# A graph and expert kernel whose front, the loading of one matrix and the place of one transposition are rearranged

### What is the reference?

```python
q2 = (x @ wq.T + bq) @ wiq.T + biq          # k2 and v2 in the same way
scores = q2 @ k2.T / 8 + mask               # mask.at[src, dst].set(w[edge_type - 1])
x = x + softmax(scores) @ v2 @ wo.T + bo
for e in range(8):                          # D = 1024, H = 2736
    h = silu(xs @ Wg[e] + bg[e]) * (xs @ W1[e] + b1[e])
    out = out + we[:, e:e + 1] * (h @ W2[e] + b2[e])
h = ln(x) @ W.T + b                         # the second graph layer: gcn_w, gcn_b
out = segment_sum(norm[:, None] * h[col], row)
```

### What does the change do?

- W of the second layer is no longer loaded and transposed in stage 1. Each expert loads one eighth of it (512 KB, in four transfers), VectorE transposes it, and GpSimd copies it to its place.
- TensorE transposes both halves of wo directly behind the sixth product and ahead of the probabilities; the copies stay on ScalarE.
- The key of each edge is spread over the partitions by GpSimd from an int16 row (partition_broadcast) and read by VectorE from SBUF. Before, TensorE did this with 24 matmuls into PSUM.
- The second half of wq comes in four pieces like the first, and TensorE waits for a piece at a time. Only one piece (before: two) is transposed in the middle of the first layer norm. VectorE takes both halves of the transposed x.
- Centroids and b2 are loaded later, the centroids' transposition moves to side work 8, and VectorE's side works come one transposition earlier.
- TensorE runs 32 matmuls on the identity ahead of its first work; the nine places of the units are renumbered, so that the first ones lie in the slots freed first.

```diff
-    LOAD_ORDER = [LQ, LIQ, LK, LIK, LV, LIV, LG, LO]
-    SECOND = (LIQ, LIK, LIV, LO)
+    LOAD_ORDER = [LQ, LIQ, LK, LIK, LV, LIV, LO]
+    HALVES = 2 * len(LOAD_ORDER)
+    SECOND = (LIQ, LIK, LIV)
...
-    add_groups("x0", 2)
+            TGROUPS.append(((name, k), first if first in ("a", "v") else "va"[(first + k) % 2]))
+
+    add_groups("x0", 2, "v")
     add_groups("cols", 1, "a")
     add_groups("edges", 1, "a")
-    add_groups("probs", 4)
+    add_groups("cen", 1, "a")
     for hf in range(2):
         add_groups(("w", LO, hf), KD, "a")
+    add_groups("probs", 4)
     add_groups("q", 2)
     TINDEX = {name: i for i, (name, _) in enumerate(TGROUPS)}
     TB = 4
+    WARM = 32
...
-            for g in range(PIECES):
+            for g in range(2 * PIECES):
                 for q in LOW_QUADRANTS:
-                    dst, src = quadrant_pieces(0, q)[g]
+                    dst, src = quadrant_pieces(g // PIECES, q)[g % PIECES]
                     sp.dma_start(dst, src).then_inc(s_piece[g], 16)
-            for i in range(1, HALVES):
+            for i in range(2, HALVES):
...
+                        sp.wait_ge(s_lgt, e + 1)
+                        for q in range(Q):
+                            sp.dma_start(lg_raw[B * q:B * (q + 1), :].rearrange("p (o i) -> p o i", i=QF),
+                                         gcn_w[bass.ds(e * P, P), q * QF:(q + 1) * QF]
+                                         .rearrange("(o b) i -> b o i", b=B)).then_inc(s_lg, 16)
...
-                nc.gpsimd.dma_start(cen, centroid).then_inc(s_rows, 16)
-                nc.gpsimd.dma_start(etw, etw_in.partition_broadcast(N)).then_inc(s_small, 16)
+                nc.gpsimd.dma_start(etw, etw_in.partition_broadcast(N)).then_inc(s_etw, 16)
+
+            def spread_keys():
+
+                pool.wait_ge(s_key16, 1)
+                nc.gpsimd.dma_start(key_row.rearrange("a (c j) -> a c j", j=P), key16).then_inc(s_krow, 16)
+                pool.wait_ge(s_krow, 16)
+                nc.gpsimd.partition_broadcast(keys.rearrange("p c j -> p (c j)").bitcast(F32), key_row.bitcast(F32),
+                                              channels=P).then_inc(s_keys, 1)
+                pool.wait_ge(s_keys, 1)
+
+            def late_loads():
+                nc.gpsimd.dma_start(cen, centroid).then_inc(s_cen, 16)
...
+            spread_keys()
...
+            def place_gcn(e):
+                pool.wait_ge(s_lgt, e + 2)
+                nc.gpsimd.tensor_copy(wt[:, :, e * P:(e + 1) * P], lg_turned.rearrange("p (k i) -> p k i", k=KD)
+                                      ).then_inc(s_lgc, 1)
...
+            take_weights(LO, 0)
+            take_weights(LO, 1)
...
-            norm(0, ln, True, lambda: (first_piece(0), first_piece(1)))
-            take(("x0", 0), aT[:, 0:HC, :], chunks(tbank[0][:, 0:HC * N]))
+            norm(0, ln, True, lambda: first_piece(0))
+            first_piece(1)
+            for hf in range(2):
+                take(("x0", hf), aT[:, hf * HC:(hf + 1) * HC, :], chunks(tbank[hf][:, 0:HC * N]))
...
-                dve.wait_ge(s_s, S_KEY + j + 1)
+                dve.wait_ge(s_keys, 1)
                 if j:
-                    dve.wait_ge(s_sd, S_KEY + j)
+                    dve.wait_ge(s_dup, j)
                 for c in range(4):
-                    last = (nc.vector.scalar_tensor_tensor(
-                        junk[:, c, :], sbank[(S_KEY + j) % 2][:, c * P:(c + 1) * P], eT[:, 3, 4 * j + c:4 * j + c + 1], tri,
-                        ALU.is_equal, ALU.mult, accum_out=dup[:, 4 * j + c:4 * j + c + 1]))
-                last.then_inc(s_sd, 1)
+                    k = 4 * j + c
+                    last = nc.vector.scalar_tensor_tensor(junk[:, c, :], keys[:, k, :], eT[:, 3, k:k + 1], tri,
+                                                          ALU.is_equal, ALU.mult, accum_out=dup[:, k:k + 1])
+                last.then_inc(s_dup, 1)
...
+            edge_rows()
+            for g in range(PIECES, 2 * PIECES):
+                first_piece(g)
             dve.wait_ge(s_const, 6)
             nc.vector.tensor_copy(ones_r[:, :], ones[:, 0:N])
-            edge_rows()
-            transpose_weights(1)
-            small_rows()
+            type_weights()
             transpose_weights(2)
+            edge_codes()
             transpose_weights(3)
+            side_work(0)
             transpose_weights(4)
-            edge_codes()
-            side_work(0)
+            side_work(1)
             transpose_weights(5)
-            side_work(1)
+            side_work(2)
             transpose_weights(6)
-            side_work(2)
+            side_work(3)
             transpose_weights(7)
-            side_work(3)
+            side_work(4)
             transpose_weights(8)
-            side_work(4)
+            side_work(5)
             transpose_weights(9)
-            side_work(5)
+            side_work(6)
             transpose_weights(10)
-            side_work(6)
+            centroid_squares()
...
-            transpose_weights(half_index(LG, 0))
             for j in range(4):
                 name = ("probs", j)
                 if taken(TINDEX[name])[0] == "v":
                     take(name, PT[:, 4 * j:4 * j + 4, :], chunks(tbank[TINDEX[name] % TB][0:N, 0:4 * N]))
-            transpose_weights(half_index(LG, 1))
...
+            def transpose_gcn(e):
+
+                dve.wait_ge(s_lg, 16 * Q * e + 16 * Q)
+                dve.wait_ge(s_lgc, e + 1)
+                nc.vector.transpose(lg_turned.rearrange("p (k o b) -> p k o b", k=KD, b=B),
+                                    lg_raw.rearrange("p (o k a) -> p k o a", k=KD, a=B)).then_inc(s_lgt, 1)
...
+            pe.wait_ge(s_pool, 2)
+            for i in range(WARM):
+
+                nc.tensor.matmul(sbank[1][:, 0:P], ident[:, :], ident[:, :], start=True, stop=True)
...
-            def spread_keys(j):
-
-                b = side(S_KEY + j)
-                for c in range(4):
-                    last = nc.tensor.matmul(b[:, c * P:(c + 1) * P], spread(ident[0:EC, 4 * j + c:4 * j + c + 1], P), e_row[:, 3, :],
-                                            start=True, stop=True)
-                last.then_inc(s_s, 1)
...
+            transpose_weights(LO, 0)
+            transpose_weights(LO, 1)
             pe.wait_ge(s_prob, 1)
             for j in range(4):
                 b = open_bank(("probs", j))
                 for i in range(4):
                     last = nc.tensor.transpose(b[0:N, i * N:(i + 1) * N], S[:, 4 * j + i, :], ident[0:N, 0:N])
                 last.then_inc(s_t, 1)
-            transpose_weights(LO, 0)
             for j in range(4):
                 wait_taken(pe, ("probs", j))
             pe.wait_ge(s_od, 2 * LIV + 2)
...
                     last = nc.tensor.matmul(b[DH * (h % 2):DH * (h % 2 + 1), (h // 2 % 4) * N:(h // 2 % 4 + 1) * N],
                                             v2[:, h * DH:(h + 1) * DH], PT[:, h, :], start=True, stop=True)
                 last.then_inc(s_s, 1)
-            transpose_weights(LO, 1)
             pe.wait_ge(s_sd, S_PV + 2)
-            for k in range(KD - TB, KD):
...
```

More of the change, by code:

```diff
@@ L40, in gnn_moe_gcn_int8_kernel @@
     UNIT, UNITS = SLOT // 2, 4
+    PLACES = [4, 5, 6, 7, 0, 1, 2, 3, 8]
+    assert len(PLACES) == RAW
     GROUPS = [range(0, 8), range(8, 16), range(16, 22)]
@@ L142, in carve @@
         def carve(rows, n, dt=F32, place="arena"):
-            words = n if dt != BF16 else -(-n // 2)
+            words = n if dt not in (BF16, I16) else -(-n // 2)
             v = places[place][0:rows, at[place]:at[place] + words]
@@ L179, in gnn_moe_gcn_int8_kernel @@
         vec_rows = carve(C_CEN, P)
+        keys = chunked(carve(P, EC * P, I16, "ring"), P)
+        key_row = carve(1, EC * P, I16, "ring")
+        at["ring"] -= EC * P // 2
         cen = carve(NE, D, place="ring")
-        sq = carve(NE, D, place="ring")
+        sq = v2[0:NE, :]
         at["arena"] = max(end, at["arena"])
@@ L219, in gnn_moe_gcn_int8_kernel @@
             w_hi.append(expert_buffer(f"w_hi{u}", [UNIT], F32R))
-        ex_at[0] = 0
-        for r in range(RAW):
+        for r, place in enumerate(PLACES):
+            ex_at[0] = place * UNIT * 4
             w_lo.append(expert_buffer(f"w_lo{r}", [UNIT], F32R))
@@ L234, in gnn_moe_gcn_int8_kernel @@
         row_sum = ring[0:1, 0, 0:N]
+        lg_raw = ring[:, WT2_SLOT, UNIT:UNIT + D]
+        lg_turned = ring[:, WT2_SLOT, UNIT + D:SLOT]
         qf = ring[0:N, 4, 0:D]
@@ L256, in gnn_moe_gcn_int8_kernel @@
         s_raw = [sem(f"s_part{r}") for r in range(RAW)]
-        s_piece = [sem(f"s_piece{g}") for g in range(PIECES)]
+        s_piece = [sem(f"s_piece{g}") for g in range(2 * PIECES)]
         s_first = sem("s_first")
@@ L281, in gnn_moe_gcn_int8_kernel @@
         s_csq = sem("s_csq")
+        s_cen = sem("s_cen")
+        s_etw = sem("s_etw")
+        s_key16 = sem("s_key16")
+        s_krow = sem("s_krow")
+        s_keys = sem("s_keys")
+        s_dup = sem("s_dup")
```

(66 more changed lines are left out.)

39 lines of the change are left out of this document (17 added, 22 removed).

### What does the profiler show before the change?

How to read it: one execution, slowest core, us unless ns; L and a number is a source line. 1 busy time by engine, 2 the same in 40 slices (tenths; PEclk the granted TensorE clock), 3 DMA queues, 4 the chain that set the end, 5 groups by cost and what they waited for, 6 DMA issues and landing times.

```text
span 968.2 us, 13055 instructions
## 1 busy us (share of the span) xinstructions
PE 922.4 (95%) x4746; PEld 691.1 (71%) x4746; DVE 808.0 (83%) x615; ACT 594.6 (61%) x496; POOL 131.0 (14%) x198
## 2 busy tenths in 40 slices
PE   4799897999999999999999999999999999999995
PEld 4799863767766876787668666866686678667752
DVE  4774786678988897989898989898999889888964
ACT  0111055756867686768677766776687668676840
POOL 3650002012100210120011001100110010001100
PEclk9879998999999999999999999999999999999977
DMA  9999987788999899999999999999999989999500
GB/s 258 338 221 211 240 266 296 272 285 281 397 376 386 295 408 372 373 309 411 363 360 338 391 370 348 359 387 375 325 374 384 379 308 400 377 383 308 222 1 16
DMA packets 120090, 308.93 MB, mean 319 GB/s; under 512 B 10364, under 2 KB 47408, under 8 KB 120064
## 3 DMA queue, kind: packets, MB, share of 16 engines
q1 hardware_dynamic: 100832, 293.23, 84.9%
q10 hardware_dynamic: 15360, 14.68, 6.5%
q0 software_dynamic: 3872, 0.67, 0.5%
HBM read 307.80 MB, written 0.39 MB: 318 GB/s over the span
## 4 chain that ended last, share of the span: by engine, by line
PE 86%; DVE 6%; DMA 3%; ACT 2%; issue 1%; ACTq 1%; SPq 0%; DVEq 0%
PE bank L1431 47%; PE bank L1446 24%; PE bank L1270 5%; PE bank L1277 3%; DVE w_lo L1046 3%; DMA ring<-in_L_gnn_wiv_dram 1%; PE bank L1455 1%; DMA ring<-in_L_gnn_wk_dram 1%; PE bank L1416 1%; PE bank L1406 1%; PE bank L1563 1%; DMA ring<-in_L_gnn_wq_dram 1%; ACTq L649 1%; PE bank L1310 1%; DVE ring L971 0%
## 5 line engine op out<-in xcount | busy, mean ns | idle before, releaser
L1046 DVE TENSOR_TENSOR w_lo<-ring,w_hi 128x2048 fp32r<-128x2048 f32 (+3 forms) x288 | 593.9, 2094 | 85.8 <-ACT w_hi L712 85.4
L712 ACT CAST w_hi<-ring 128x2048 fp32r<-128x2048 f32 (+3 forms) x288 | 495.6, 1739 | 205.6 <-PE bank L1431 132.1
L1431 PE MATMUL bank<-w_hi,x_hi 128*96 128x512 f32 (+1 forms) x768 | 194.1, 375 | 0.0
L1431 PE MATMUL bank<-w_hi,x_lo 128*96 128x512 f32 (+1 forms) x768 | 190.9, 370 | 0.0
L1431 PE MATMUL bank<-w_lo,x_hi 128*96 128x512 f32 (+1 forms) x768 | 190.4, 370 | 0.0
L1431 PEld LDWEIGHTS bank<-w_hi,x_lo 128*96 128x96 f32 x768 | 123.7, 162 | 36.6
L1431 PEld LDWEIGHTS bank<-w_lo,x_hi 128*96 128x96 f32 x768 | 123.1, 162 | 36.5
L1431 PEld LDWEIGHTS bank<-w_hi,x_hi 128*96 128x96 f32 x768 | 119.6, 162 | 37.3 <-issue 5.0
L1446 PE MATMUL bank<-w_hi,h_hi 128*96 128x512 f32 (+1 forms) x340 | 94.2, 395 | 0.0
L1446 PE MATMUL bank<-w_hi,h_lo 128*96 128x512 f32 (+1 forms) x340 | 93.7, 394 | 0.0
L1446 PE MATMUL bank<-w_lo,h_hi 128*96 128x512 f32 (+1 forms) x340 | 93.6, 394 | 0.0
(11 more groups left out here) (212 smaller groups left out, 603.4 us busy)
## 6 DMA issues: line engine op xcount, KB each, us to landing
ring<-in_L_ffn_W_dram SPq DMA_DIRECT2D x144, 1024.0 KB, 8.1
ring<-in_L_ffn_Wg_dram SPq DMA_DIRECT2D x64, 1024.0 KB, 6.4
ring<-in_L_ffn_Wg_dram SPq DMA_DIRECT2D x32, 688.0 KB, 5.3
ring<-in_L_ffn_W_dram SPq DMA_DIRECT2D x32, 688.0 KB, 4.1
ring<-in_L_gnn_wo_dram SPq DMA_DIRECT2D x2, 2048.0 KB, 14.2
arena<-in_L_ffn_rhs_dram SPq DMA_DIRECT2D x8, 512.0 KB, 8.6
ring<-in_L_ffn_W_dram SPq DMA_DIRECT2D x8, 512.0 KB, 8.7
ring<-in_L_gnn_wq_dram ACTq DMA_DIRECT2D x16, 128.0 KB, 7.6
```

What stands on the lines that cost most here:

```text
L712: nc.scalar.copy(hi, raw).then_inc(s_hi, 1)
L1046: nc.vector.tensor_tensor(lo, raw, hi.bitcast(F32), ALU.subtract).then_inc(s_lo, 1)
L1431: last = nc.tensor.matmul((gate_banks, up_banks)[kind][hb][0:N, 0:w], xp[:, k, :], part[:, i, hb * w:(hb + 1) * w], start=False, stop=(par ...
```

### How long did it take before?

| what | value |
|---|---|
| time, median of 3 (lowest to highest) | 970.99 us (969.96 to 971.5) |
| profiled execution: its time, span | 969.89 us, 968.2 us |
| granted TensorE clock, mean | 0.971 |
| busy: PE, DVE, ACT, POOL | 922.4, 808.0, 594.6, 131.0 us |
| memory traffic | 308.93 MB, mean 319 GB/s, highest of 40 slices 411 GB/s |
| DVE transposition of one half (L971) | 4.44 us |
| landing of one 1 MB unit, of a 512 KB block of rhs | 8.1 us, 8.6 us |
| landing of one 512 KB quadrant of W | 11.1 us |
| the first of 64 matmuls of product 0; the last of wo's product ends | 13.64 us; 161.94 us |
| ScalarE's copies of wo's tiles before its product | 16, some 0.5 us each |

### What happened to the run time?

The kernel now needs 0.97% less time.

The kernel after takes 961.55 us (median of 4, 960.21 to 962.75), the kernel before, run beside it, 971.17 us (median of 4). The ratio is 0.9903, with a 95% interval of 0.9886 to 0.9920: about 9.5 us, or 1%, less (the two medians lie 9.6 us apart). The profiled execution of after took 960.21 us, its span is 958.5 us.

What follows compares the result with a forecast made beforehand. TensorE bounds the kernel to about 880 us, idling up to 162 us only where VectorE's list or a transfer holds it. Front gains of 11 to 12 us less losses net 8 to 9 us: 962.5 us, range 954 to 971 us.

Steps and rivals of the forecast that it cites:

- the keys, the largest term: In the front: spreading the edges' keys leaves TensorE's path, saving 3.8 and 2.0 us.
- a term of 4 to 5 us: In the front: half of TensorE's idle time in three stretches won by wq in pieces and earlier VectorE side works.
- Only the front can give: Whole kernel: TensorE is busy 520 of 520 us in the experts, so time can fall only in the front.
- One piece of wq less transposed ahead of the layer norm: In the front: one piece's transposition leaves TensorE's path ahead of the layer norm, saving 1.3 us.
- wo's transpositions in one row: In the front: wo's sixteen copies fill 8 us of ScalarE, delaying probabilities and the v2 product; loss 1 to 2 us.
- The removal of W from the front brings nothing: In the front: W's transpositions were not on the path, so removing them gains nothing.
- The experts lose 1 us: In the experts: 0.5 MB more loaded each, a VectorE transposition and a GpSimd copy fit; 1 us lost in all.
- the rival way: In the experts: transfers already at their limit, so 4.2 MB more cost 18 us, giving 980 us; slower by over 0.2%: 0.10.

### Why was the prediction right, and which of its steps were not?

Predicted were 962.5 us, measured 961.55 us, against 971.17 us before. The sum came out right by errors that cancelled, which is luck: the keys, the largest term, brought nothing that lasted, and the main cause was only a part of a term of 4 to 5 us. The terms as stated leave 8 to 10 us; 8.5 us were taken.

**The main cause.** It is the order of VectorE's list, in which its short side works (on the edges and the mask) and its transpositions of the matrices stand. Before, each side work on the edges and the mask stood behind one transposition more, and those transpositions wait for their data; VectorE takes its list in order, so TensorE waited for results whose inputs lay ready. With the side works alone moved ahead of one transposition in the kernel before, it took 961.1 us against 969.5 us (ratio 0.9925, 0.9900 to 0.9949); in the front TensorE idled for 5.7 us instead of 12.9 us and was busy for 128.5 us instead of 135.4 us with the same matmuls. With this order alone put back in the kernel after, it took 966.8 us (ratio 0.9976 to before, 0.9962 to 0.9989; the whole change has 0.9903), which leaves a quarter of the gain. The trace of that run has TensorE idle for 8.19 us behind a reduction that stood behind a transposition waiting 12.49 us for wv. The Trainium skill, "TensorE: Matmul & The Clock Gate", section "Architectural detail: the array is 16× 32×32, not 1× 128×128", calls the queues of ScalarE and VectorE strictly first in, first out; the trace of the kernel before agrees, with the keys ready at 38.7 us and read at 48.05 us.

**The second cause.** ScalarE's queue: half of its transfers of wq's second half stood behind a copy and were issued at 13.2 us instead of by 10.7 us. With that removed as well, the kernel before took 955.9 us against 969.5 us (ratio 0.9859, 0.9822 to 0.9896), and the product with wq's second half started at 24.5 us instead of 27.7 us.

**The prediction point by point:**

- *Only the front can give.* Right. It ends 9.9 us earlier (152.06 against 161.93 us), and all that follows takes 806.4 against 806.3 us.
- *The spreading of the keys leaves TensorE and saves 5.8 us.* This step failed. The matmuls did lie on TensorE's list (three groups, 7.9 us together in the trace before), but with them put back into the kernel after it took 958.8 us and not more than the 961.6 us of after. A saving counts only as far as the next engine is ready: GpSimd's comparisons of the edges ended at 58.0 us, TensorE stood 3.75 us before that, and the product behind the wait took 9.37 us instead of 7.36 us. From the second product to the seventh the kernel takes 52.5 us with the keys on GpSimd and 52.8 us with them on TensorE.
- *One piece of wq less transposed ahead of the layer norm, 1.3 us.* The first product did start 1.6 us earlier (12.08 us). I had left out the 32 matmuls on the identity: the first product takes 7.36 us with them and 9.28 us without. None of this was needed: the kernel before with only VectorE's order and ScalarE's queue changed has the longer stretch and no such matmuls, and took 955.9 us. And with these matmuls, the pieces of wq, the keys and wo's order all undone the kernel after took 959.6 us.
- *Half of TensorE's idle time in three stretches of the front is won, 4 to 5 us, by wq in pieces and VectorE's side works one place earlier.* The mechanism was right, TensorE waiting for a result that stands late in VectorE's list, and the size was off. Its order is worth 5 us by the medians and 7 us by the ratios when undone, and 8 us when done alone; ScalarE's queue, which the sum did not name, 4 to 5 us more. I had priced the idle time and not the slower matmuls around it, although the rows showed the clock at 0.73 and 0.74 there. In the whole change, though, the idle time was not won: from the first product to the end of wo's it is 13.3 us after and 12.9 us before, since waits for GpSimd, for wiq and for wv took the place of the old ones.
- *wo's transpositions in one row, ahead of the probabilities, cost 1 to 2 us.* A little less: from the end of the product with wiv to the start of that with wo it is 147.99 - 136.65 = 11.3 us before and 138.09 - 125.87 = 12.2 us after, 0.9 us more. This is not the price of the order in every case: with the old order put back, together with the keys, the pieces and the early matmuls, the same stretch took 15.1 us.
- *The removal of W from the front brings nothing.* This step failed too. W's transpositions were off the path, but its transfers ran beside those of wiv: with W neither loaded nor transposed in the kernel before (its graph convolution multiplies with whatever lies in the buffer), it took 967.1 us against 969.5 us (ratio 0.9978, 0.9965 to 0.9991). In the whole change wo moved into the gap, was issued at 76.9 us beside wv, and took more than that back by the medians: with wo's first half issued some 11 us later, the kernel after took 954.8 us (ratio 0.9845, 0.9820 to 0.9869) instead of 961.6 us. The traced executions of the two lie 2.0 us apart (spans 956.5 and 958.5 us).
- *The experts lose 1 us, and by the rival way 18 us to full transfer queues.* Neither is seen. The share of the transfers in the profile stood at 0.99 before and is 1.00 now, and the traffic rose from 366 to 370 GB/s; a share of 0.99 was no limit, and the same measure shows 1.10 and 1.11 in the front of the kernel before. What told it from the start is that ScalarE's conversions wait for TensorE and hardly ever for data. With W left out of the experts no kernel was run; the 806 us of the rest are read from the two traces.

At the first product with wk the kernel after was 18.0 us ahead. This lead was won by VectorE's order, ScalarE's queue, the keys and the pieces together, and 8 us of it were given back: to GpSimd's late comparisons with the lower clock behind them, to wo's early transfer, and to two slower pieces around 110 us, the last scores (2.35 against 1.34 us) and the product with wiv (15.8 against 14.0 us), which ran behind a wait of TensorE of 2.7 us. How the lead splits among its parts was not measured one by one, since they absorb each other.

### What carries over to other kernels?

When several engines work down fixed lists against each other, look for a short result whose input is ready standing behind a long step that waits for data, and move it up; this alone was worth more here than 8 us of matmuls taken off the bounding engine. Price a saving only as far as the next wait, and ask which engine or transfer sets that wait. When a transfer is taken out of a schedule, look at what moves into its place: an early issue of something not urgent takes from the urgent one beside it.

### What was not expected of the hardware?

- TensorE's clock made the long waits cost more than their length. The same product (x64 in the traces, 128x128 against 128x96, fp32) mostly took 7.3 to 7.4 us where the granted clock was 1.00 and 9.0 to 10.5 us where windows show 0.68 to 0.81. In the kernel after, a wait of 3.75 us was followed by three pieces that together took 3.8 us longer than without it (2.15, 2.04 and 9.37 us instead of 1.24, 1.20 and 7.36 us). These are windows of the kernel after over the wait for GpSimd and the pieces behind it:

```profile
47.00:54.40 7.40, 7.29 (x66) 7.13 (x64) 7.20 (x20) 4.08 (x9) 7.40 (x15) 1.00 1.11 339
54.40:58.00 3.60, 0.00 (x0) 0.00 (x0) 0.00 (x0) 0.97 (x4) 3.60 (x9) 0.70 1.09 266
58.00:62.00 4.00, 3.96 (x49) 3.96 (x49) 3.91 (x2) 0.00 (x0) 3.99 (x8) 0.50 1.11 292
62.00:71.20 9.20, 9.20 (x68) 9.20 (x68) 7.67 (x4) 0.00 (x0) 3.32 (x7) 0.78 1.14 235
```

  The seventh column of numbers is the clock: 1.00 is 2.4 GHz and 0.50 is 1.2 GHz; 0.70 and 0.78 are windows that hold some of both. It fell here while TensorE idled and rose again while it worked. The Trainium skill, "TensorE: Matmul & The Clock Gate", section "What's actually happening", states just these two rates, which these rows bear out: no window lies below 0.50.

  Waits are not the whole of it. With VectorE's list moved up alone, a product at 47.92 us took 9.01 us at 0.81 although TensorE had worked without a pause for 20 us, the last 2 us of them on a spreading of the keys. And the first product of the kernel before took 9.28 us in a window that shows 1.00. Neither was followed up.
- GpSimd's reduction over the partitions, eight times in each kernel and the same in both programs, took 2.65 us in all kernels built on the one before and 0.73 us in all built on the one after. No engine waited for it, and what makes the difference was not looked into.
- Kernels with a shorter front did not keep all of it: with the list moved up alone, stage 1 ended at 148.0 us and the rest took 809.8 us, against 806.3 us in the kernel before; with wo issued later it ended at 147.9 us and the rest took 808.6 us. This was read off the traces only.
